# MLP of a convolution block: half-precision parts for the second projection and for TensorE's taps, another split of the nine taps

### What does this kernel compute?

```python
def _L0_conv_ref(x, ...):                      # x: (4, 256, 64, 64) float32
    tx = x.transpose(0, 2, 3, 1)
    n1 = _ln(tx, ln1_w, ln1_b)
    ...                                        # three dilated attentions t1, t2, t3, a 1x1 convolution, a pooled branch
    tr = jax.nn.relu(_bn(_conv1x1(cat, tc_trans_w) + ...)).transpose(0, 2, 3, 1)
    tr = tr + _mlp(_ln(tr, ln2_w, ln2_b), ...)
    return tr.transpose(0, 3, 1, 2)

def _mlp(x_bhwc, c1_w, ...):
    xc = x_bhwc.transpose(0, 3, 1, 2)
    h = _bn(_gelu(_conv1x1(xc, c1_w) + c1_b[None, :, None, None]), bn1_g, bn1_b)       # 256 -> 1024 channels
    dw = jax.lax.conv_general_dilated(h, dw_w, (1, 1), 'SAME', feature_group_count=h.shape[1], ...)  # 3x3 taps, channel by channel
    dw = dw + dw_b[None, :, None, None]
    h = _bn(_gelu(dw + h), bn2_g, bn2_b)
    out = _bn(_conv1x1(h, c2_w) + c2_b[None, :, None, None], bn3_g, bn3_b)              # 1024 -> 256 channels
    return out.transpose(0, 2, 3, 1)

x = x + _L0_conv_ref(_gn(x), ...)
```

### Which lines change?

The second projection and TensorE's taps take two half-precision parts of each operand (high, and low as the difference), and three matmuls (high x high, high x low, low x high) replace one in float32. TensorE sums the three taps of the window's lower row for every group, VectorE the six others. ScalarE writes the high part of the first Gelu's scaled output (`own_high`) and that of the second Gelu as one instruction more each; GpSimd subtracts for the low parts (`low1`, `low2`). The diagonal weights, which VectorE made anew in each image, are made once in the setup, stored, and loaded for each image; the second projection's weights are stored as halves. In the last strip of one row TensorE has no taps, and VectorE's first instruction of a group writes the bank.

```diff
-PE_TAPS = (2, 3)
-V_TAPS = tuple(9 - n for n in PE_TAPS)
-STRIP_TAPS = HT // 2 * sum(V_TAPS)
-def taps_before(m):
-    return m // 2 * sum(V_TAPS) + m % 2 * V_TAPS[0]
+PE_TAPS = (6, 7, 8)
+V_TAPS = 6
+STRIP_TAPS = HT * V_TAPS
...
+        h2h = [room[:, i * CHUNK:(i + 1) * CHUNK].bitcast(F16).rearrange("p (s n) -> p s n", s=2) for i in range(2)]
+        diag = room[:, 5120:5120 + HT * len(PE_TAPS) * P].bitcast(F16).rearrange("p (m k s n) -> p m k s n", m=HT, k=len(PE_TAPS), s=2)
+        c2h = work[:, 0:HT * C].bitcast(F16).rearrange("p (s m c) -> p s m c", s=2, m=HT)
+        dwh = room[:, 1024:1024 + HT * 9 // 2].bitcast(F16).rearrange("p (m k) -> p m k", m=HT)
+        dwl = room[:, 1100:1100 + HT * 9].rearrange("p (m k) -> p m k", m=HT)
...
+            sp.dma_start(c2_dram, c2h).then_inc(c_saved, 16)
+            sp.dma_start(diag_dram, diag).then_inc(c_saved, 16)
+            sp.wait_ge(c_saved, 3 * 16)
...
+                sp.dma_start(diag, diag_dram).then_inc(diag_in, 16)
...
+            def low1(b, m, s):
+                n = (b * NCH + s) * HT + m
+                pool.wait_ge(own_high, n + 1 + START)
+                settle()
+                pool.wait_ge(h_done, n + 1 + START)
+                settle()
+                nc.gpsimd.tensor_tensor(hb16[m % 2][:, 1, :, 1:W + 1], hs[:, m, 2:KB, 1:W + 1], hb16[m % 2][:, 0, :, 1:W + 1], ALU.subtract).then_inc(own_low, 1)
+            def low2(b, m, s, k0, k1):
+                n = (b * TAIL_STRIPS + s) * HT + m
+                pool.wait_ge(gelu2_done, n + 1 + START)
+                settle()
+                nc.gpsimd.tensor_tensor(h2h[m % 2][:, 1, k0 * W:k1 * W], h2[m % 2][:, k0 * W:k1 * W], h2h[m % 2][:, 0, k0 * W:k1 * W], ALU.subtract).then_inc(h2_low, 1)
...
             def strip(b, s, rows, fresh, before, after):
                 if not fresh:
+                    for m in range(HT):
+                        low2(b, m, s, *rows)
                     return
                 if not before:
-                    affine1(b, 0, s)
-                    affine1(b, 1, s)
+                    for m in range(2):
+                        affine1(b, m, s)
+                        low1(b, m, s)
                 for m in range(HT):
                     if m + 2 < HT:
                         if before and m == 0:
                             pool.wait_ge(shift_done, (b * NCH + s) * HT + START)
                         affine1(b, m + 2, s)
+                        low1(b, m + 2, s)
                     elif after:
                         pool.wait_ge(shift_done, (b * NCH + s) * HT + m + 2 - HT + 1 + START)
                         affine1(b, m + 2 - HT, s + 1)
+                        low1(b, m + 2 - HT, s + 1)
                     shift(b, m, s)
+                    low2(b, m, s, *rows)
...
                 def taps(m, k0, k1):
+                    if not fresh:
+                        return
                     j = m % HT
-                    if fresh:
-                        pe.wait_ge(h_done, n * HT + m + 1 + START)
+                    pe.wait_ge(own_low, n * HT + m + 1 + START)
                     if m == 0:
-                        pe.wait_ge(diag_done, b + 1 + START)
-                        if not fresh:
-                            pe.wait_ge(hs_zero, b * 2 + 2 + START)
+                        pe.wait_ge(diag_in, (b + 1) * 16)
                     if before or m >= 4:
                         pe.wait_ge(gelu2_done, f * HT + (m - 3) + START)
-                    for k in range(PE_TAPS[j % 2]):
-                        last = mm(tap_bank[j][:, k0 * W:k1 * W], diag[j // 2 * sum(PE_TAPS) + j % 2 * PE_TAPS[0] + k],
-                                  hs[:, j, k0 + k // 3:k1 + k // 3, k % 3:k % 3 + W], start=(k == 0), stop=(k == PE_TAPS[j % 2] - 1))
+                    for i, (s0, s1) in enumerate([(0, 0), (0, 1), (1, 0)]):
+                        for k in range(len(PE_TAPS)):
+                            last = mm(tap_bank[j][:, k0 * W:k1 * W], diag[:, j, k, s0, :], hb16[j % 2][:, s1, k0:k1, k:k + W],
+                                      start=(i + k == 0), stop=(i == 2 and k == len(PE_TAPS) - 1))
                     last.then_inc(dw_ready, 1)
                 def down(m, k0, k1):
-                    pe.wait_ge(gelu2_done, f * HT + m + 1 + START)
+                    pe.wait_ge(h2_low, f * HT + m + 1 + START)
                     if m == 0:
                         pe.wait_ge(res_done, f * CT + START)
                         pe.wait_ge(c2_in, (b + 1) * 16)
                     j = m % HT
                     for t in range(CT):
-                        last = mm(bank[5 + t][:, k0 * W:k1 * W], c2_w[:, j, t * P:(t + 1) * P], h2[m % 2][:, k0 * W:k1 * W],
-                                  start=(j == 0), stop=(j == HT - 1))
+                        for i, (s0, s1) in enumerate([(0, 0), (0, 1), (1, 0)]):
+                            last = mm(bank[5 + t][:, k0 * W:k1 * W], c2_w[:, s0, j, t * P:(t + 1) * P], h2h[m % 2][:, s1, k0 * W:k1 * W],
+                                      start=(j == 0 and i == 0), stop=(j == HT - 1 and i == 2))
                     last.then_inc(c2_ready, 1)
...
+            link(v.tensor_copy(c2h[:, 0], c232))
+            v.tensor_tensor(c2h[:, 1], c232, c2h[:, 0], ALU.subtract)
+            link(v.tensor_copy(dwh, dw_w[:]))
+            link(v.tensor_tensor(dwl, dw_w[:], dwh, ALU.subtract))
+            for m in range(HT):
+                for i, k in enumerate(PE_TAPS):
+                    v.tensor_scalar(diag[:, m, i, 0, :], ident, dw_w[:, m, k:k + 1], None, ALU.mult)
+                    v.tensor_scalar(diag[:, m, i, 1, :], ident, dwl[:, m, k:k + 1], None, ALU.mult)
...
-            def diagonals(b):
-                for m in range(HT):
-                    for k in range(PE_TAPS[m % 2]):
-                        last = v.tensor_scalar(diag[m // 2 * sum(PE_TAPS) + m % 2 * PE_TAPS[0] + k], ident, dw_w[:, m, k:k + 1], None, ALU.mult)
-                last.then_inc(diag_done, 1)
             def tail(b, s, rows, fresh, before, after):
                 n = b * NCH + s
                 f = b * TAIL_STRIPS + s
                 def taps(m, k0, k1):
-                    tap0 = f * STRIP_TAPS + taps_before(m)
+                    tap0 = f * STRIP_TAPS + m * V_TAPS
                     if fresh:
                         dve.wait_ge(h_done, n * HT + m + 1 + START)
-                    elif m == 0:
-                        dve.wait_ge(hs_zero, b * 2 + 2 + START)
-                    dve.wait_ge(dw_ready, f * HT + m + 1 + START)
+                        dve.wait_ge(dw_ready, n * HT + m + 1 + START)
+                    else:
+                        dve.wait_ge(shift_done, (n - 1) * HT + m + 1 + START)
+                        dve.wait_ge(gelu2_done, f * HT + (m - 3) + START)
                     sums = tap_bank[m][:, k0 * W:k1 * W].rearrange("p (r w) -> p r w", r=k1 - k0)
-                    for i, k in enumerate(range(PE_TAPS[m % 2], 9)):
+                    for k in range(V_TAPS):
                         win = hs[:, m, k0 + k // 3:k1 + k // 3, k % 3:k % 3 + W]
-                        if i:
-                            dve.wait_ge(tap_done, tap0 + i + START)
-                        v.scalar_tensor_tensor(sums, win, dw_w[:, m, k:k + 1], sums, ALU.mult, ALU.add).then_inc(tap_done, 1)
+                        if k:
+                            dve.wait_ge(tap_done, tap0 + k + START)
+                        if fresh or k:
+                            last = v.scalar_tensor_tensor(sums, win, dw_w[:, m, k:k + 1], sums, ALU.mult, ALU.add)
+                        else:
+                            last = v.tensor_scalar(sums, win, dw_w[:, m, k:k + 1], None, ALU.mult)
+                        last.then_inc(tap_done, 1)
...
                 def gelu1(m):
+                    j = m % HT
                     act.wait_ge(c1_ready, n * HT + m + 1 + START)
                     act.wait_ge(h_done, n * HT + max(m - 1, 0) + START)
                     if m == 0:
-                        act.wait_ge(hs_zero, b * 2 + 1 + START)
-                    fn(gt[m % 2], bank[3 + m % 2][:, :], ACT.Gelu, bias=hb[:, m % HT:m % HT + 1]).then_inc(gelu1_done, 1)
+                        act.wait_ge(hs_zero, b + 1 + START)
+                    fn(gt[m % 2], bank[3 + m % 2][:, :], ACT.Gelu, bias=hb[:, j:j + 1]).then_inc(gelu1_done, 1)
+                    act.wait_ge(gelu1_done, n * HT + m + 1 + START)
+                    act.wait_ge(dw_ready, n * HT + max(m - 1, 0) + START)
+                    fn(hb16[m % 2][:, 0, :, 1:W + 1], gt[m % 2].rearrange("p (r w) -> p r w", r=CH_ROWS), ACT.Identity,
+                       scale=hs1[:, j:j + 1], bias=HV["mlp_bn1_b"][:, j:j + 1]).then_inc(own_high, 1)
                 def gelu2(m, k0, k1):
-                    act.wait_ge(tap_done, f * STRIP_TAPS + taps_before(m + 1) + START)
+                    act.wait_ge(tap_done, f * STRIP_TAPS + (m + 1) * V_TAPS + START)
                     if before or m >= 2:
```

(53 more changed lines are left out.)

### What does the profiler show before the change?

How to read it: one execution, slowest core, us unless ns; L and a number is a source line. 1 busy time by engine, 2 the same in 40 slices (tenths; PEclk the granted TensorE clock), 3 DMA queues, 4 the chain that set the end, 5 groups by cost and what they waited for, 6 DMA issues and landing times.

```text
span 5340.8 us, 113776 instructions
## 1 busy us (share of the span) xinstructions
PE 4801.2 (90%) x36260; PEld 3046.9 (57%) x36260; DVE 3645.4 (68%) x8153; ACT 2127.9 (40%) x4280; POOL 1801.2 (34%) x2241
## 2 busy tenths in 40 slices
PE   4999999799699999879968999988997899998898
PEld 3467777344347777634434777763443477775444
DVE  3556666699555666679955566658994566665898
ACT  0345555322135555532213555552222355555222
POOL 0035556222004555522200455552210145554221
PEclk7999999899799999989979999999997999999999
DMA  3043332000114333200011333320001233332000
GB/s 132 12 88 70 76 65 60 25 28 24 45 24 86 68 78 64 69 11 24 24 45 39 81 68 75 63 62 11 24 25 44 47 81 71 75 62 54 20 24 21
DMA packets 631888, 276.20 MB, mean 52 GB/s; under 512 B 474164, under 2 KB 611376, under 8 KB 628400
## 3 DMA queue, kind: packets, MB, share of 16 engines
q1 hardware_dynamic: 631344, 269.36, 21.3%
HBM read 141.89 MB, written 72.50 MB: 40 GB/s over the span
## 4 chain that ended last, share of the span: by engine, by line
PE 61%; DVE 23%; issue 6%; ACT 3%; POOL 3%; DMA 2%; DVEq 1%; SPq 0%; POOLq 0%; ACTq 0%
DVE bank L1220 18%; PE bank L753 9%; PE bank L800 8%; PE bank L785 7%; PE bank L767 6%; PE bank L791 4%; PE bank L757 3%; PE bank L733 2%; PE bank L736 2%; PE bank L775 2%; PE bank L702 2%; PE bank L721 2%; PE bank L717 2%; PE bank L707 2%; POOL work L596 2%
## 5 line engine op out<-in xcount | busy, mean ns | idle before, releaser
L596 POOL TENSOR_TENSOR work<-work 100x512 f16<-100x512 f32 x836 | 966.7, 1156 | 1370.7 <-ACT work L1290 1160.1
L1220 DVE SCALAR_TENSOR_TENSOR bank<-keys,dw_w,bank 128x512 f32<-128x512 f32 (+2 forms) x1872 | 1280.1, 696 | 86.3 <-PE bank L898 29.5
L1088 DVE TENSOR_REDUCE mx<-bank 128x4 bf16<-128x400 f32 x836 | 476.6, 570 | 529.5 <-PE bank L736 508.2
L753 PE MATMUL bank<-room,work 128*100 128x256 f16 x5016 | 687.6, 273 | 0.0
L1289 ACT ACTIVATE work<-bank 100x512 f16<-100x512 f32 x836 | 499.4, 597 | 470.2 <-PE bank L757 470.2
L898 PE MATMUL bank<-keys,room 128*128 128x512 f32 (+2 forms) x1440 | 620.4, 564 | 14.1 <-POOL keys L551 7.5
L1395 ACT ACTIVATE room<-bank,hvec 128x512 f32<-128x512 f32 (+2 forms) x288 | 184.3, 640 | 1098.3 <-DVE bank L1220 1098.3
L800 PE MATMUL bank<-n,qkv_w 128*128 128x512 f16 x2352 | 576.9, 383 | 41.5 <-DVE n L1082 40.6
L753 PEld LDWEIGHTS bank<-room,work 128*100 128x100 f16 x5016 | 589.6, 131 | 0.1
L910 PE MATMUL bank<-room,keys 128*128 128x512 f32 (+2 forms) x1152 | 526.3, 583 | 57.9 <-ACT room L1395 53.2
L1103 DVE TENSOR_TENSOR work<-bank,rec 64x128 f32<-64x128 f32 x1672 | 482.6, 289 | 41.6 <-PE bank L775 1.0
(11 more groups left out here) (144 smaller groups left out, 6587.5 us busy)
## 6 DMA issues: line engine op xcount, KB each, us to landing
work<-vimg SPq DMA_DIRECT2D x836, 101.6 KB
vimg<-work SPq DMA_DIRECT2D x384, 130.0 KB, 2.5
room<-work SPq DMA_DIRECT2D x1024, 32.0 KB, 2.0
room<-work SPq DMA_DIRECT2D x576, 36.0 KB, 2.1
g<-x_dram SPq DMA_DIRECT2D x8, 2048.0 KB, 9.9
room<-x_dram SPq DMA_DIRECT2D x56, 256.0 KB, 3.1
out_dram<-room SPq DMA_DIRECT2D x56, 256.0 KB, 2.3
work<-c_halves SPq DMA_DIRECT2D x4, 1024.0 KB, 4.9
```

Source lines behind the costliest of these rows:

```text
L596: nc.gpsimd.tensor_tensor(ph[n % 2][:, 1], pb[n % 2], ph[n % 2][:, 0], ALU.subtract).then_inc(weights_low, 1)
L753: mm(bk[0:NK, t * 256:(t + 1) * 256], kk[:, s0 * CT + t, :], q[:, s1, t, blk.turn].rearrange("p h q -> p (h q)"), start=(t == 0 and m == 0 ...
L1088: v.tensor_reduce(mx[:, n % 2, 0:PAIRS], bank[n % 2][:, 0:4 * NK].rearrange("p (j n) -> p j n", j=PAIRS), AX_X, ALU.max).then_inc(max_done, 1)
L1220: v.scalar_tensor_tensor(sums, win, dw_w[:, m, k:k + 1], sums, ALU.mult, ALU.add).then_inc(tap_done, 1)
```

### How fast was the old version?

| what | value |
|---|---|
| median of 3 runs | 5341.29 us (5340.84 to 5348.07) |
| the profiled execution | 5342.93 us, span 5340.8 us |
| mean granted TensorE clock | 0.954 |
| busy, share of the span | PE 90%, VectorE (DVE) 68%, ScalarE (ACT) 40%, GpSimd (POOL) 34% |
| the chain that ended last | PE 61%, DVE 23% (18% of the span on L1220) |
| one strip's stretch of the MLP, 1144 to 1187 us | PE 42.04, DVE 41.40, ACT 10.37, POOL 9.34 us busy of 43; granted clock 1.00 |

### Faster or slower?

Change in run time: -0.81%.

The changed kernel takes 5299.49 us (5299.2 to 5301.81), 0.9919 of the time before (95% interval 0.9902 to 0.9936): faster by some 42 us, about half of the 89 us that were forecast.

What follows compares the result with a forecast made beforehand. VectorE was taken to pace the MLP: 32 x 3.05 = 98 us saved, some 4 more from shorter last strips, less 10 to 20 for setup and about 1 an image, leaving about 88; predicted 5252 us, range 5225 to 5290.

Steps and rivals of the forecast that it cites:

- 3.05 us less in each strip: VectorE in the MLP: 48 + 4 instructions a strip instead of 52 + 4, an estimated 39.7 us instead of 42.74.
- 10 to 20 us: Setup: a one-time cost of some 10 to 20 us for making the diagonals and storing them.
- the stated 88 us: Whole kernel: the net gain left after the setup and the longer image starts, about 88 us.
- since the taps run ahead: Second projection: TensorE's order can hide the some 2 us that the second Gelu's low part adds before it.
- A sum of engine times: MLP strip after the change: TensorE's matmuls take 36.4 us, still under VectorE's estimated 39.7.
- the 5.6 us a group: Strongest opposite case: GpSimd, slowed beside VectorE, takes 5.6 us instead of 3.5, 45 a strip, 5410 in all; slower: 0.08.
- the longer start of an image: Start of each image: about 1 us lost per image, set against the gain.

### Why was the prediction wrong?

**The main cause.** The forecast, 5252 us with a range of 5225 to 5290, saw VectorE as the pace of the MLP and 3.05 us less in each strip from four instructions fewer; each full strip gave 1.72 us (42.74 to 41.02). The rest went into two losses at the end of each strip, where VectorE does the residual sums. One is a wait of 1.08 us for the second projection's last group, which is late on TensorE. The other is VectorE's second pair of residual instructions, held for 0.9 us while GpSimd does one of the new subtractions; while the wait is there, most of this second loss hides behind it. When TensorE multiplied that last group ahead of the next strip's taps instead of behind them, and nothing else was changed, the kernel took 5287.4 us instead of 5299.5; with only the first residual pair's result left in PSUM for the second pair to read, 5281.4; with both, 5259.7 us, inside the range. The two losses account for 40 of the 47 us between forecast and result. Another 7 are the setup: the forecast named 10 to 20 us for it, but its sum comes to the stated 88 us only with the 10, and 17.1 were measured.

**The step that failed** is the sentence that the longer way from VectorE's last tap to the second projection, some 2 us more, could be hidden by TensorE's order, "since the taps run ahead". The taps did run ahead: between the strips' ends VectorE never waited for them. But the same order puts the strip's last projection behind the first projection and the taps of the next strip, 3.3 us of TensorE's work, and VectorE's residual sums wait for exactly this projection. Before the change the order was the same and TensorE early enough: that projection began 2.8 us before VectorE had ended the taps ahead of the residual sums, now it begins 0.7 us before (1158.07 against 1158.76), and takes 1.46. A sum of engine times (36.4 us of TensorE against 39.7 of VectorE) says nothing of which matmuls come last.

**Why TensorE was late with 3 us of room a strip.** While VectorE does the residual sums it finishes no taps, so the chain through two Gelu instructions and a subtraction runs dry and TensorE idles 2.75 us before the second projection of the next strip's group 1. Behind that gap the granted clock is 0.61 for 4.4 us, and 12 matmuls take 4.3 us instead of 2.6. The room was thereby spent: 36.4 us of work, 2.75 idle and 1.7 for the clock are 40.9 of 41.0 us. With 14 matmuls of no use shortly ahead of the gap, 0.51 us of it were left, the granted clock stayed at 1.00, the wait was gone and the kernel 11 us faster, so the time at the lower clock is a cause and not a bystander. In the kernel with only the operand in PSUM, the first image's strips before the clock first fell behind that gap had no wait, and those after it had. With four matmuls in place of six in the first projection the wait went as well, the way through ScalarE and GpSimd being the same, so the longer way alone is not enough to make it.

**What the forecast left out** is that GpSimd's new work could slow VectorE at all; only the reverse was considered. The taps, with one operand and the result in PSUM, were not slowed: 48 of them take 37.2 us after, at 0.77 a piece as before. The second residual instructions read two tensors from SBUF, and one of them waits for GpSimd's subtraction to end. The page "SBUF — State Buffer" of the Trainium skill (SBUF: two separate sides) states this as a lock of a shared port pair: VectorE's instruction with two SBUF inputs or a GpSimd one that reads SBUF, whichever starts first, has it for the whole instruction. The traces agree in both directions: with the last projection moved ahead of the taps the pair takes 2.31 us instead of 1.41; before the change, when VectorE came first, GpSimd was held, 1.60 us for a scaling that otherwise takes 0.77. In this stretch of the timelines of VectorE and GpSimd before the change the two stand side by side:

```profile
1149.98 1.41 DVE L1234 SCALAR_TENSOR_TENSOR room<-room,small 128x512 f32<-128x512 f32 x2
...
1150.35 1.60 POOL L551 TENSOR_SCALAR keys<-keys,small,hvec 128x512 f32<-128x512 f32 x1 [1.13 <-ACT keys L1389]
```

The scaling of 1.60 us was in the trace before the change; it would have been the warning.

**What held.** VectorE's 48 taps and four residual instructions are worth 39.6 us a strip once nothing holds them (forecast 39.7). GpSimd's operations took 0.77 (1.33 beside the residual sums), 1.16 and 1.16 us; the 5.6 us a group that the forecast feared of them did not come: 27.2 us busy in a stretch of 41. The setup cost 17.1 us (forecast 10 to 20), the longer start of an image 1.7 (forecast about 1): the first tap comes 10.9 us after TensorE begins the MLP, before it was 9.2.

**Not each part of the change paid.** With the second projection alone put back to float32 the kernel took 5285.9 us, 13.6 less than with the whole change. It needs 0.4 us more of TensorE a group, but neither the second Gelu instruction nor GpSimd's subtraction. What brought the gain are the taps: six instructions a group on VectorE instead of seven or six. What the projection's halves are worth once the two losses are gone was not measured.

**Left open**: why, with the residual's operand in PSUM, of two gaps of TensorE of nearly equal length (2.38 and 2.37 us) one was followed by the lower clock and the other not.

### What carries over to other kernels?

When an engine at the edge of being the bottleneck gets work taken off, find the places where it waits for the end of something (a reduction, an accumulation, a strip) and read there what stands before it in the other engine's queue; the sum of the other engine's work does not show it. Moving work to GpSimd is not free for VectorE: look for VectorE instructions with two SBUF tensors, and give one of them its operand from PSUM. And remove losses in pairs: each of the two here was worth 12 to 18 us alone and 40 us with the other.

### What was not expected of the hardware?

- The lock between VectorE and GpSimd costs the later one what is left of the other's work: 0.9 us on VectorE behind a subtraction of 1.16 us, 0.8 us on GpSimd, whose scaling began 1.04 us before the end of two residual instructions. An operand in PSUM instead of SBUF ended it, at the same 0.70 us a piece (two in 1.40).
- In a stage where TensorE is busy for 38.3 of 41 us, its clock fell behind an idle stretch of 2.75 us, to a mean of 0.61 over the next 4.4 us, and with 14 matmuls more a strip, which do nothing useful, the kernel took 11 us less. With the last projection ahead of the next strip's taps, TensorE's two gaps of a strip took 1.85 and 1.57 us, and the granted clock over two strips was 1.00.
